# Fusion projections that contract 192 channels as 128 + 64 rows instead of 96 + 96

**Profiler page.** One profiled execution on the slowest core, in us unless ns is written; L12 is line 12 of the kernel. 1 busy time (PEld: TensorE's weight loads), 2 busy tenths in 40 slices (PEclk: granted clock), 3 DMA queues, 4 the chain that ended last, 5 costly groups with the idle time before them and its releaser, 6 DMA issues. The chain is left out here.

```text
span 3329.7 us, 86388 instructions
## 1 busy us (share of the span) xinstructions
PE 2941.5 (88%) x30110; PEld 2584.1 (78%) x30111; DVE 1890.6 (57%) x5792; ACT 901.9 (27%) x2326; POOL 1393.6 (42%) x1948
## 2 busy tenths in 40 slices
PE   2788888886999999999999999999996499999998
PEld 1577567743888888888888888888886499999998
DVE  2578678763566666666666666666675333333332
ACT  0455455542222222222222222222221011111111
POOL 6333223411244444444444444444455244444443
PEclk9999999985999999999999999999997799999999
DMA  1000000001011111111111111111111655655563
GB/s 41 13 0 0 1 1 0 0 1 54 31 46 53 42 49 53 45 45 45 45 45 45 45 45 45 45 45 45 45 54 32 227 193 190 194 191 198 192 190 115
DMA packets 122537, 229.07 MB, mean 69 GB/s; under 512 B 44943, under 2 KB 84139, under 8 KB 122120
## 3 DMA queue, kind: packets, MB, share of 16 engines
q1 hardware_dynamic: 73992, 92.42, 9.3%
q10 hardware_dynamic: 22032, 90.25, 8.5%
q0 software_dynamic: 26352, 44.60, 4.0%
HBM read 175.86 MB, written 56.06 MB: 70 GB/s over the span
## 5 line engine op out<-in xcount | busy, mean ns | idle before, releaser
L772 POOL TENSOR_SCALAR f_ob<-f_rt 99x192 f32<-99x192 f32 x192 | 145.6, 767 | 491.2 <-DVE f_rt L1149 491.1
L1369 PE MATMUL m_y<-m_wo,m_hidT 128*128 x1836 | 324.0, 326 | 0.7 <-DVE m_ob L1446 0.7
L847 PE MATMUL f_bank<-f_w_tok,f_patches 128*99 128x192 f32 x1536 | 290.0, 333 | 19.8 <-DMA f_patches<-in_patches 19.8
L1270 POOL DMA_INDIRECT out<-m_ob,m_ids x153 | 158.5, 1036 | 342.2 <-DVE m_ob L1446 334.6
L1369 PEld LDWEIGHTS m_y<-m_wo,m_hidT 128*128 128x128 f32 x1836 | 294.8, 190 | 1.1 <-issue 1.0
L763 POOL DMA_INDIRECT expert_table<-f_tid_i,f_slot x192 | 193.1, 1006 | 177.2 <-DVE f_slot L1107 117.4
L847 PEld LDWEIGHTS f_bank<-f_w_tok,f_patches 128*99 128x99 f32 x1536 | 239.8, 168 | 20.8 <-issue 20.0
L918 PEld LDWEIGHTS f_bank<-f_va,f_at 128*77 128x77 f32 (+2 forms) x3072 | 252.4, 159 | 0.1
L918 PE MATMUL f_bank<-f_va,f_at 128*77 128x65 f32 (+2 forms) x3072 | 251.2, 242 | 0.0
L1434 DVE TENSOR_SCALAR m_hidT<-m_u 128x384 f32<-128x384 f32 x153 | 85.3, 557 | 275.8 <-PE m_u L1358 274.0
L1352 PE MATMUL m_u<-m_xa,m_wi 128*128 128x128 f32 x1836 | 231.1, 276 | 1.6 <-ACT m_xa L1308 1.6
(11 more groups left out here) (221 smaller groups left out, 6726.0 us busy)
## 6 DMA issues: line engine op xcount, KB each, us to landing
m_wi<-in_wi ACTq DMA_DIRECT2D x153, 576.0 KB
f_patches<-in_patches SPq DMA_DIRECT2D x64, 594.0 KB, 4.6
token_rows<-f_rt SPq DMA_DIRECT2D x64, 150.0 KB
token_rows<-f_rt SPq DMA_DIRECT2D x64, 148.5 KB
m_wo<-in_wo SPq DMA_DIRECT2D x1, 9216.0 KB, 25.7
token_rows<-f_rt SPq DMA_DIRECT2D x64, 116.7 KB
out<-f_ob SPq DMA_DIRECT2D x64, 74.2 KB
out<-f_ob SPq DMA_DIRECT2D x64, 73.5 KB
```

The source lines that it names most:

```text
L772: mm = pool.tensor_scalar(ob[:, q, n, :], rt[:, q, n, 0:D], rt[:, q, n, 2 * D:2 * D + 1], None, ALU.mult)
L847: mm = pe.matmul(B[0][0:CH, n * D:(n + 1) * D], xk[:, p2, k, n * CH:(n + 1) * CH], wt[:, k, :], start=(k == 0), stop=(k == KP - 1))
L1270: pool.indirect_dma_start(out=out.rearrange("b t n -> (b t) n"), out_offset=bass.IndirectOffsetOnAxis(ap=idt[:, p:p + 1], axis=0), in_=ob[ ...
L1369: mm = pe.matmul(ps_y[:, 0:D], hidT[:, par, f, :], wo[:, ds(e, 1), f, :].rearrange("p e n -> p (e n)"), start=(f == 0), stop=(f == FC - 1))
```

**Timings so far.**

| what | value |
|---|---|
| median of three runs | 3335.89 us (3331.95 to 3341.38) |
| the profiled execution's own time | 3331.54 us |
| its span in the profile | 3329.7 us |
| mean granted TensorE clock | 0.948 of full speed |
| TensorE matmuls | 2941.5 us busy (88%), 30110 instructions |
| TensorE weight loads | 2584.1 us busy (78%) |
| VectorE | 1890.6 us busy (57%) |
| GpSimd | 1393.6 us busy (42%) |
| ScalarE | 901.9 us busy (27%) |

**Reference program.**

```python
h = jnp.concatenate([tok_ref(x), txt_ref(x_txt)], axis=1)          # 64 x 274 x 192
h = h + attn_ref(_layernorm(h))
h = h + ffn_ref(_layernorm(h))

def attn_ref(x, Wq, Wk, Wv, Wo, Wg):                                # H, D = 4, 64; DIM = 256
    q = feature_map((x @ Wq).reshape(Bx, Tx, H, D))                 # elu(x) + 1
    k = feature_map((x @ Wk).reshape(Bx, Tx, H, D))
    v = (x @ Wv).reshape(Bx, Tx, H, D)
    def step(carry, inp):
        S, z = carry
        S = S + ki[..., :, None] * vi[..., None, :]
        z = z + ki
        num = jnp.einsum('bhd,bhde->bhe', qi, S)
        den = jnp.maximum(jnp.sum(qi * z, axis=-1), 1e-06)
        return ((S, z), num / den[..., None])
    ...
    return out @ Wo * jax.nn.sigmoid(x @ Wg)

def ffn_ref(x, ln_w, w_router, wi, wo):
    normed = (x * rsqrt(mean(x * x) + EPS)) * ln_w
    logits = normed @ w_router                                      # 192 -> 16 experts
    ...
```

**Change tried.** The 192 channels of `xT` and `nT` are split as 128 + 64 rows. The 64 rows of the rest of `xT` are held twice, on partitions 0 to 63 and 64 to 127, and so are the rests of the weights of queries, keys, values and gate. A projection then makes its 128-row products first and the 64-row rests of two products after them, one from the lower and one from the upper half of the rows, next to each other in the order of issue. For values and gate all six 128-row products come first, and the six rests after them in pairs. VectorE now copies the first bank, of 128 rows, and ScalarE copies the second, of 64 rows, twice. The router's products keep their number. The diff leaves out nothing but the context between its parts.

```diff
--- before.py
+++ after.py
@@ -588,12 +588,12 @@
         wt = S.sb("w_tok", [128, KP, D])
         posb = S.sb("pos_bias", [CH, 2, D])
         bias = S.sb("bias", [CH, 2, D])
-        wq = S.sb("wq", [128, KD, DIM])
-        wk = S.sb("wk", [128, KD, DIM])
-        wv = S.sb("wv", [128, KD, DIM])
-        wg = S.sb("wg", [128, KD, D])
+        wq = S.sb("wq", [128, 2, DIM])
+        wk = S.sb("wk", [128, 2, DIM])
+        wv = S.sb("wv", [128, 2, DIM])
+        wg = S.sb("wg", [128, 2, D])
         wo = S.sb("wo", [128, DIM // 128, D])
-        wr = S.sb("wr", [128, KD, EXP])
+        wr = S.sb("wr", [128, 2, EXP])
         lnw = S.sb("lnw", [CH, D])
         mask = S.sb("mask", [CH, ATW])
         tri = S.sb("tri", [CH, CH], BF16)
@@ -612,7 +612,7 @@
         ms1, ms2, ms3 = (S.sb(n, [CH, NC_]) for n in ("ms1", "ms2", "ms3"))
         ln = S.sb("ln", [CH, NC_, D])
 
-        xT = S.sb("xT", [128, 2, KD, PADT])
+        xT = S.sb("xT", [128, 2, 2, PADT])
         e_sb = S.sb("e", [128, 4, SEQ])
         r_sb = S.sb("r", [128, 4, SEQ])
         qk = S.sb("qk", [128, 2, 4, PADT])
@@ -625,7 +625,7 @@
         gated = S.sb("gated", [CH, NC_, D])
         ln2 = S.sb("ln2", [CH, NC_, D])
         rt = S.sb("rt", [CH, 2, NC_, ROW])
-        nT = S.sb("nT", [128, KD, PADT])
+        nT = S.sb("nT", [128, 2, PADT])
         best = S.sb("best", [CH, NC_])
         eq, less, ex = (S.sb(n, [CH, NC_, EXP]) for n in ("eq", "less", "ex"))
         esum = S.sb("esum", [CH, NC_])
@@ -809,8 +809,8 @@
                         act.activation(r_sb[:, n, :], B[3 + n][:, 0:SEQ], ACT.Relu).then_inc(qk_read, 1)
                 if c:
                     act.wait_ge(nT_turned, i - 2)
-                    act.activation(nT[0:96, 0, 0:SEQ], B[1][0:96, 0:SEQ], ACT.Copy)
-                    act.activation(nT[0:96, 1, 0:SEQ], B[2][0:96, 0:SEQ], ACT.Copy).then_inc(nT_ready, 1)
+                    act.activation(nT[:, 0, 0:SEQ], B[1][:, 0:SEQ], ACT.Copy)
+                    act.activation(nT[0:D1, 1, 0:SEQ], B[2][0:D1, 0:SEQ], ACT.Copy).then_inc(nT_ready, 1)
                 if b1:
                     act.wait_ge(vg_done, 4 * (i - 1) + 1)
                     act.activation(va[0:CH, q, 0:2, :, 0:AD], B[3][0:CH, :].rearrange("p (c h e) -> p c h e", c=2, h=AH), ACT.Copy).then_inc(vg_ready, 1)
@@ -822,7 +822,8 @@
                     act.activation(th[:, q, 2, :], B[6][0:CH, 0:D], ACT.Tanh, scale=0.5).then_inc(vg_ready, 1)
                 if a:
                     act.wait_ge(xT_turned, i + 1)
-                    act.activation(xT[0:96, p2, 0, 0:SEQ], B[1][0:96, 0:SEQ], ACT.Copy).then_inc(xT_lo, 1)
+                    act.activation(xT[0:D1, p2, 1, 0:SEQ], B[2][0:D1, 0:SEQ], ACT.Copy)
+                    act.activation(xT[D1:128, p2, 1, 0:SEQ], B[2][0:D1, 0:SEQ], ACT.Copy).then_inc(xT_hi, 1)
                 if b2:
                     act.wait_ge(oT_turned, i - 1)
                     act.activation(oT[:, 0, 0:SEQ], B[1][:, 0:SEQ], ACT.Copy).then_inc(oT_ready, 1)
@@ -851,10 +852,10 @@
 
             def turned(source):
 
-                for k in range(KD):
-                    for n in range(NC_):
-                        mm = pe.transpose(B[1 + k][0:96, C_OFF[n]:C_OFF[n] + C_LEN[n]],
-                                          source[0:C_LEN[n], n, 96 * k:96 * k + 96], ident[0:C_LEN[n], 0:C_LEN[n]])
+                for n in range(NC_):
+                    rows, to = slice(0, C_LEN[n]), slice(C_OFF[n], C_OFF[n] + C_LEN[n])
+                    pe.transpose(B[1][:, to], source[rows, n, 0:D0], ident[rows, rows])
+                    mm = pe.transpose(B[2][0:D1, to], source[rows, n, D0:D], ident[rows, rows])
                 return mm
 
             def attend(m, p2, projected):
@@ -887,23 +888,39 @@
                     pe.wait_ge(h2_ready, m - 1)
                 elif attended:
                     pe.wait_ge(vg_ready, 4 * m)
-                for n, (w, c) in enumerate(((wq, 0), (wq, 1), (wk, 0), (wk, 1))):
-                    for k in range(KD):
-                        mm = pe.matmul(B[3 + n][:, 0:SEQ], w[:, k, 128 * c:128 * c + 128], xT[:, p2, k, 0:SEQ],
-                                       start=(k == 0), stop=(k == KD - 1))
-                    mm.then_inc(qk_done, 1)
+                for w, first in ((wq, 0), (wk, 2)):
+                    for c in range(2):
+                        pe.matmul(B[3 + first + c][:, 0:SEQ], w[:, 0, 128 * c:128 * c + 128], xT[:, p2, 0, 0:SEQ],
+                                  start=True, stop=False, skip_group_check=True)
+                    for c in range(2):
+                        rows = slice(D1 * c, D1 * c + D1)
+                        pe.matmul(B[3 + first + c][:, 0:SEQ], w[rows, 1, 128 * c:128 * c + 128], xT[rows, p2, 1, 0:SEQ],
+                                  start=False, stop=True, skip_group_check=True).then_inc(qk_done, 1)
 
             def values_gate(m, p2, attended):
-                for n, (w, width, chunks) in enumerate(((wv, DIM, (0, 1)), (wv, DIM, (2,)), (wg, D, (0, 1)), (wg, D, (2,)))):
-                    if attended:
-                        pe.wait_ge(masked, 8 * (m - 1) + n + 5)
-                    else:
-                        pe.wait_ge(qk_read, 4 * m + n + 1)
-                    for c, cc in enumerate(chunks):
-                        for k in range(KD):
-                            mm = pe.matmul(B[3 + n][0:CH, c * width:(c + 1) * width], xT[:, p2, k, C_OFF[cc]:C_OFF[cc] + CH], w[:, k, :],
-                                           start=(k == 0), stop=(k == KD - 1))
-                    mm.then_inc(vg_done, 1)
+
+                parts = [(0, 0, wv, DIM, 0), (0, DIM, wv, DIM, 1), (1, 0, wv, DIM, 2), (2, 0, wg, D, 0), (2, D, wg, D, 1), (3, 0, wg, D, 2)]
+
+                def part(j, level, rows, start):
+                    bank, col, w, width, cc = parts[j]
+                    return pe.matmul(B[3 + bank][0:CH, col:col + width], xT[rows, p2, level, C_OFF[cc]:C_OFF[cc] + CH], w[rows, level, :],
+                                     start=start, stop=(level == 1), skip_group_check=True)
+
+                for j in range(6):
+                    bank, col = parts[j][0:2]
+                    if col == 0:
+                        if attended:
+                            pe.wait_ge(masked, 8 * (m - 1) + bank + 5)
+                        else:
+                            pe.wait_ge(qk_read, 4 * m + bank + 1)
+                    part(j, 0, slice(0, 128), col == 0)
+                low, high = slice(0, D1), slice(D1, 128)
+                part(0, 1, low, False)
+                part(3, 1, high, False)
+                part(1, 1, low, False).then_inc(vg_done, 1)
+                part(4, 1, high, False)
+                part(2, 1, low, False).then_inc(vg_done, 1)
+                part(5, 1, high, False).then_inc(vg_done, 2)
 
             def numerators(m, p2, projected):
                 pe.wait_ge(masked, 8 * m + 8)
@@ -1125,7 +1142,7 @@
                     mm.then_inc(o_ready, 1)
                 if a:
                     dve.wait_ge(xT_turned, i + 1)
-                    dve.tensor_copy(xT[0:96, p2, 1, 0:SEQ], B[2][0:96, 0:SEQ]).then_inc(xT_hi, 1)
+                    dve.tensor_copy(xT[:, p2, 0, 0:SEQ], B[1][:, 0:SEQ]).then_inc(xT_lo, 1)
                 if b2:
                     dve.wait_ge(oT_turned, i - 1)
                     dve.tensor_copy(oT[:, 1, 0:SEQ], B[2][:, 0:SEQ]).then_inc(oT_high, 1)
@@ -1542,8 +1559,10 @@
 
     for n, w in (("a_wq", "L0_attn_Wq"), ("a_wk", "L0_attn_Wk"), ("a_wv", "L0_attn_Wv"), ("a_wg", "L0_attn_Wg"),
                  ("w_router", "L0_ffn_w_router")):
-        r[n] = np.zeros((128, KD, a[w].shape[1]), f)
-        r[n][0:96] = a[w].reshape(KD, 96, -1).transpose(1, 0, 2)
+        r[n] = np.zeros((128, 2, a[w].shape[1]), f)
+        r[n][:, 0], r[n][0:D1, 1] = a[w][0:D0], a[w][D0:D]
+        if n != "w_router":
+            r[n][D1:128, 1] = a[w][D0:D]
     r["a_wo"] = a["L0_attn_Wo"]
     r["ln_w"] = a["L0_ffn_ln_w"]
     s, t = np.arange(CH)[:, None], np.arange(SEQ)[None, :]
```

**Predicted.** A fusion turn was taken to alternate between VectorE's pace in attention and a busy TensorE afterwards. Saving 0.85 less 0.4 and 0.1 us leaves 0.35 us a turn: 3336 - 22 = 3314, taken as 3318 us for low clock; range 3275 to 3375.

**After the run.** About level: a run takes 0.43% less time than it did.

The changed kernel takes 3316.5 us against 3332.2 us, medians of 14 runs each; the ratio is 0.9957, with a 95% interval of 0.9946 to 0.9968. The change makes the kernel faster by 0.43%, or 15.7 us. The forecast was 3318 us.

The account below looks back on a forecast made before the run.

Parts of the forecast that it names:

- some more low clock: Fusion stage: longer waits should bring somewhat more low TensorE clock, raising the forecast from 3314 to 3318 us.
- row-tiled products are cheaper: Expert stage, taken as the measure: 1656 products of 64 rows take 130.0 us against 208.6 us full, ratio 0.62.
- the sum for values and gate: Fusion turn: savings in values and gate less the costs of ScalarE's copies leave 0.35 us a turn, 22 us over 64.
- 0.85 us saved by the 64-row rests: Values and gate, 3.81 + 2.00 us: the row-tiled half runs at full clock speed and saves an estimated 0.85 us.
- 0.4 given back ahead of the numerators by ScalarE's copy: Ahead of the numerators: ScalarE's copy of 512 columns, 597 ns, stands bare and takes back an estimated 0.4 us.
- 0.1 for the second copy of the 64 rows: Transposes of the output: a second copy of 64 rows on ScalarE delays them by about 0.1 us.
- queries and keys gain nothing: Queries and keys, 3.86 us a turn: some 0.7 us saved only lengthens the wait on VectorE, so gain 0.
- The wait for VectorE that was to swallow the saving: Attention, second half: TensorE waits for VectorE's mask products in 55 turns, 90.1 us in all, 1.6 us a turn.
- the slow rival: Fusion stage: longer and new waits lengthen the low-clock stretch by 1.5 us of work a turn, about 3375 us; slower 0.28.

**Why the prediction was right, and where only its sum was.**

**The time was right; the account behind it was not.** A gain of 22 us, cut to 18 for some more low clock, was forecast, and 15.7 us were measured (3332.2 to 3316.5 us). That these lie so close is luck. The cause of the gain is that fewer turns of the fusion stage run at TensorE's low clock: 19 of 57 after, 30 of 57 before, at about 2 us each. With the low clock taken out of most turns of both kernels the gain is gone. With VectorE's loop written out, which removes the long wait after each jump back, the kernel before takes 3228.7 us and the changed one 3233.2 us. With TensorE kept busy through that wait by nine products whose result nothing reads, they take 3304.4 and 3303.2 us.

**That row-tiled products are cheaper held, in part.** The forecast took 0.62 of a full product's time. At the full clock the six 64-row rests of values and gate take 1.53 us where half of 4.56 us stood before, a ratio of 0.67.

**The step that failed is the sum for values and gate, 0.35 us a turn.** It took 0.85 us saved by the 64-row rests, 0.4 given back ahead of the numerators by ScalarE's copy, and 0.1 for the second copy of the 64 rows. In the turns at the full clock the products save 0.64 us: the rests 0.75, less 0.10 that the six 128-row products ahead of them take more than half of before (2.38 us). ScalarE's copy gives back 0.27 us as a bare wait and the numerators 0.08 more, near the 0.4. The wait for the copies and the transposes behind it take 0.17 us, not 0.1. With 0.06 us more for queries, keys and attention together, only 0.06 us a turn remains (25.057 to 24.994 us), some 4 us over 64 turns. When no turn had the low clock and VectorE's chain was shorter, the turn with the change was the longer one, 24.77 against 24.63 us.

**That queries and keys gain nothing was right.** They take 3.37 us in place of 3.79, and the attention behind them 4.57 in place of 4.09; alone, this half made the kernel slower, 3340.0 us (ratio 1.003). The wait for VectorE that was to swallow the saving, 1.6 us a turn, is a mean of unlike turns: some 5 us in those of a jump back, 0.5 to 0.9 us in the others. And VectorE was only half of the reason. With its chain shortened by moving a block of work, the saving still did not come: ScalarE's reads of the four banks, 0.8 us each, then set the pace, and with the change the last of them ends 0.25 us later in the turn.

**The low clock was weighed with the wrong sign.** Longer waits were taken to bring more of it. More of it did fall into the attention, where TensorE idles anyway (1.10 us a turn at the low clock after, 0.77 before), and less into values and gate, where TensorE is the limit (0.96 after, 1.41 before). All 12 turns of a jump back have a mean clock of 0.84 to 0.89, in both kernels. The Trainium skill, page "TensorE: Matmul & The Clock Gate", section "HAM oscillation — how this bites in real kernels", tells of a loop whose repeated wait drops the clock in every pass; the trace agrees with these 12 turns, one to a pass. The difference lies in the turns behind them. Before, each jump turn stands at 0.89, and in 11 of 12 cases the next turn is at the low clock too; after, seven stand at 0.84, and behind six of those the next turn keeps the full clock. What decides this was not settled: of the 45 turns without a jump back 18 have the low clock before and 7 after, each half of the change alone left 14 or 13, and no run moved one wait in small steps to see when a turn tips over.

**The price given for the slow rival does not come out of its own terms.** It was 3375 us for a low stretch longer by 1.5 us of work a turn; over 64 turns 1.5 us are 96 us, and half of that 48 us, and neither leads there from 3336 or 3314 us.

**What was missed is the price of a change of height.** Each step between 128-row and 64-row products in queries and keys, three a turn, leaves the weight load idle for 0.36 us. The Trainium skill, page "TensorEngine Tiling (Array Packing)", section "Key Properties", says that switching the tiling mode drains the engine; the trace agrees with that idle time. In time of the turn a change costs less, an estimated 0.1 to 0.2 us: two more of them in values and gate cost 0.26 us together. The change keeps these few by making all 128-row products first. With values and gate alternating between the heights the kernel took 3780.1 us, 14% more than the changed kernel.

**What to carry to other kernels.**

Before pricing a change from one turn of a loop, look at the granted clock of several: a turn at the low clock makes every product in it look longer, and a change that only shifts where the low clock falls can gain or lose more than its own work. To learn what a change is worth, measure it with the disturbance removed from both kernels; here a written-out loop on one engine removed most of it and was worth 98 us, six times the change itself. Products of unlike heights belong in groups, and a first result that another engine waits for is held back when it is paired with a second: ScalarE's first read started 0.66 us later here.

**What the runs showed of the hardware that was not expected.**

- After each jump back of its loop, VectorE idled 4.5 us ahead of its first two instructions, with nothing shown that it waited for; written out as straight code for all turns, it showed 0.4 us in all, and the kernel before went from 3327.0 to 3228.7 us.
- Nine products whose result nothing reads made the kernel before 24 us faster (3328.0 to 3304.4 us): TensorE's clock stayed at 1.00 through the long wait in 11 of the 12 turns that had it.
- Alternating 128-row and 64-row products added 2 us to a stretch of 4.56 us at the full clock, and in 33 of 57 turns the clock then fell and stayed low through values, gate and numerators, where the trace puts the idle time of the weight loads on "issue" and on no other engine. Alternating in queries and keys, ahead of a wait, added 0.73 us, and none of the 45 turns without a jump back had the low clock.
